# A graph network's incidence build: integer hot rows for two source blocks from one 96-row product, and low one-hots matched by 16 numbers of two words

## The edit

Each row of `stack` now stands for a pair of source blocks: six kinds of rows instead of three (a bit of the lane and the place of the target, each times 1, the pair number and its square), interleaved in 96 partitions. One product with 400 columns gives, for 16 groups, 25 numbers that ScalarE casts to 32-bit integers, whose four bytes hold what two FP16 patterns held. Products go from 294 with 392 columns to 147 with 400, casts from 147 of 784 elements to 147 of 400. The low one-hots are matched against 16 numbers instead of 32, and the second operation writes two words for each. The decoding gets more operations (some on ScalarE), the tables sent through memory are twice as large, and the stack arrives by one transfer a tile instead of three. The diff is cut to its core; operations that only make constants, and the new order of waits, are left out.

```diff
-HOT_RING = 4
+HOT_RING = 2
...
-    rtab = nc.dram_tensor("rows_table", [ROWS, 3, WIDE], FP16, kind="Internal").ap()
+    rtab = nc.dram_tensor("rows_table", [ROWS, KINDS, WIDE], FP16, kind="Internal").ap()
...
-    hots = sb("hots", [128, HOT_RING, USTEPS, HPITCH], FP16)
+    hots = sb("hots", [128, HOT_RING, BSTEPS, QUADS], I32)
...
+        return min(STEPS * (u // 2 + 1) + (0 if u == 0 else 2 + u % 2), BLOCKS * STEPS)
...
+    def send_first_rows(eng, part):
+
+        for stage, (rows_made, count) in enumerate(((exact_ready, 1), (early_rows_ready, 1), (rows_ready, 1))):
+            k = 2 * stage + part
+            eng.wait_ge(rows_made, count)
+            eng.dma_start(stack[k:96:KINDS, 0, 0], rows[0:16, k]).then_inc(first_in[0], 16)
+        for k in range(part, KINDS, 2):
+            eng.dma_start(stack[k:96:KINDS, 0, 1], rows[16:32, k]).then_inc(first_in[1], 16)
...
+            sp.dma_start(stack[0:96, 0, 2:PER_TILE],
+                         rtab[32:ROWS].rearrange("(j i) k e -> (i k) j e", i=16)).then_inc(stack_in, 16)
...
-                    p(nc.gpsimd.tensor_tensor(out=rows[:, 1], in0=q_rows[:], in1=rows[:, 0], op=ALU.mult))
+                    pool.wait_ge(exact_ready, t + 1)
+                    p(nc.gpsimd.tensor_tensor(out=rows[:, 2:4], in0=rows[:, 0:2], in1=pairs_twice, op=ALU.mult))
                 else:
-                    nc.gpsimd.tensor_tensor(out=rows[:, 2], in0=q_rows[:], in1=rows[:, 1],
+                    nc.gpsimd.tensor_tensor(out=rows[:, 4:6], in0=rows[:, 2:4], in1=pairs_twice,
                                             op=ALU.mult).then_inc(rows_ready, 1)
...
-            nc.vector.memset(stack[0:96], 0.0).then_inc(stack_zeroed, 1)
...
+            v(nc.vector.tensor_scalar(curve[:, 2], curve[:, 1], square, level, ALU.mult, ALU.add))
+            v(nc.vector.tensor_scalar(curve[:, 1], curve[:, 0], line, 2.0, ALU.mult, ALU.mult))
+            v(nc.vector.tensor_tensor(out=curve[:, 3], in0=curve[:, 1], in1=curve[:, 2], op=ALU.add))
+            nc.vector.tensor_tensor(out=select[:].rearrange("p (w v) -> p w v", w=WORDS),
+                                    in0=curve[:, 3].unsqueeze(1).to_broadcast([96, WORDS, PAIRS]),
+                                    in1=mask[:].unsqueeze(2).to_broadcast([96, WORDS, PAIRS]),
+                                    op=ALU.mult).then_inc(select_ready, 1)
...
+            def save_p(t):
...
+                nc.vector.tensor_scalar(p_ints_wide, fine_low[t], 127, 0x4300, ALU.bitwise_and,
+                                        ALU.bitwise_or).then_inc(p_saved, 1)
+                nc.vector.tensor_scalar(lane_wide, fine_low[t], 128, 7, ALU.bitwise_and,
+                                        ALU.logical_shift_left).then_inc(bits_ready, 1)
+                dve.wait_ge(bits_ready, 2 * t + 1)
+                nc.vector.tensor_scalar(lane_bits, lane_bits, 4096.0, None, ALU.add).then_inc(bits_ready, 1)
+                dve.wait_ge(bits_ready, 2 * t + 2)
+
+            def weigh(t):
+                save_p(t)
+                dve.wait_ge(place_ready, 2 * t + 1)
...
+                v(nc.vector.scalar_tensor_tensor(rows[:, 0].bitcast(U16), distance, 4.0, lane_bits, ALU.is_le, ALU.mult))
+                dve.wait_ge(place_ready, 2 * t + 2)
+                nc.vector.tensor_tensor(out=rows[:, 1], in0=rows[:, 0], in1=place, op=ALU.mult).then_inc(exact_ready, 1)
+
+            def decode_first():
+                weigh(0)
+                dve.wait_ge(exact_ready, 1)
+                dve.wait_ge(pairs_ready, 1)
+                nc.vector.tensor_tensor(out=rows[:, 2:4], in0=rows[:, 0:2], in1=pairs_twice, op=ALU.mult).then_inc(early_rows_ready, 1)
+                dve.wait_ge(early_rows_ready, 1)
+                nc.vector.tensor_tensor(out=rows[:, 4:6], in0=rows[:, 2:4], in1=pairs_twice, op=ALU.mult).then_inc(rows_ready, 1)
...
-                                        raw.unsqueeze(2).to_broadcast([128, TILE_LOWS, 2]), 0x73, None, ALU.bitwise_and)
-                v(nc.vector.tensor_scalar(quarter, raw, 12, None, ALU.bitwise_and))
-                nc.vector.tensor_scalar(lanes[t % 2].bitcast(I32), quarter, float(1 << 24), 132.75 * 2.0 ** 23, ALU.mult,
-                                        ALU.add).then_inc(keys_made, 1)
-
-            def match_quads(b):
+                                        raw.unsqueeze(2).to_broadcast([128, TILE_LOWS, 2]), 0x63, None, ALU.bitwise_and)
+                nc.vector.tensor_scalar(lane, raw, 12, 8, ALU.bitwise_and, ALU.logical_shift_left).then_inc(lane_split, 1)
+                nc.vector.tensor_scalar(word, raw, 16, None, ALU.bitwise_and).then_inc(lane_split, 1)
+                dve.wait_ge(lane_split, 2 * t + 2)
+                pair_of = lanes[t % 2].bitcast(I32)
+                nc.vector.tensor_scalar(pair_of, word, 65535.0 / 16, 1.0, ALU.mult, ALU.add).then_inc(lane_shifts, 1)
+                dve.wait_ge(lane_shifts, t + 1)
+                nc.vector.scalar_tensor_tensor(pair_of, lane, float(0x4280), pair_of, ALU.add,
+                                               ALU.mult).then_inc(keys_made, 1)
...
-                key = keys[:, steps, :].unsqueeze(2).to_broadcast([128, LSTEPS, QUADS // 2, 2])
+                key = keys[:, steps, :].unsqueeze(2).to_broadcast([128, LSTEPS, HEADS // 2, 2])
                 val = (iota_ps.rearrange("e (v t) -> e v t", t=2).unsqueeze(1)
-                       .to_broadcast([128, LSTEPS, QUADS // 2, 2]))
+                       .to_broadcast([128, LSTEPS, HEADS // 2, 2]))
...
-                lane = lanes[tile % 2][:, j * LSTEPS:(j + 1) * LSTEPS].unsqueeze(2).to_broadcast([128, LSTEPS, QUADS])
-                nc.vector.tensor_tensor(out=low_words[b % LOS_RING], in0=matches[b % 3].rearrange("e (s v) -> e s v", v=QUADS),
-                                        in1=lane, op=ALU.mult).then_inc(los_ready, 1)
+                mine = lanes[tile % 2].bitcast(BF16).rearrange("e (s w) -> e s w", w=2)[:, j * LSTEPS:(j + 1) * LSTEPS]
+                heads = matches[b % 3].rearrange("e (s v) -> e s v", v=HEADS)
+                nc.vector.tensor_tensor(out=low_words[b % LOS_RING], in0=heads.unsqueeze(3).to_broadcast([128, LSTEPS, HEADS, 2]),
+                                        in1=mine.unsqueeze(2).to_broadcast([128, LSTEPS, HEADS, 2]),
+                                        op=ALU.mult).then_inc(los_ready, 1)
...
-                for bank, (u, k) in enumerate(slots(m)):
...
-                    ins = nc.tensor.matmul(diff[m % 2][:, bank, 0:HALF],
-                                           stack[0:80, t % 2, j, k * 128:(k + 1) * 128],
-                                           select[0:80, i * HALF:(i + 1) * HALF], start=True, stop=True)
-                ins.then_inc(diff_ready, 1)
+            def weigh_hots(s):
+                (b, k), (t, j) = divmod(s, STEPS), divmod(s // STEPS, PER_TILE)
+                if s >= 4:
+                    pe.wait_ge(weights_ready, s - 3)
...
+                nc.tensor.matmul(diff_bank(s), stack[0:96, t % 2, j, k * 128:(k + 1) * 128], select[:],
+                                 start=True, stop=True).then_inc(diff_ready, 1)
...
-                pe.wait_ge(weights_ready, pairs_of(u))
+                pe.wait_ge(weights_ready, STEPS * (u // 2 + 1))
...
-                nc.scalar.activation(bass.AP(to.tensor, to.offset, [to.ap[0], [step, 2], [STEPS * HPITCH, 8], [1, BLOCKS]]),
-                                     diff[m % 2][:, :, 0:HALF].rearrange("p i (g v) -> p i g v", v=BLOCKS),
-                                     ACT.Relu, scale=BOTH / EDGE_UNIT).then_inc(weights_ready, 1)
+            def find_targets(t):
+                act.wait_ge(fine_in[t][1] if t < 2 else later_in[1], 16 * max(t - 1, 1))
+                if t > 0:
+                    act.wait_ge(exact_ready, t)
+                nc.scalar.activation(distance_ends, fine_ends[t], ACT.Abs, bias=centre[:, 0, t:t + 1])
+                for k in range(2):
+                    ins = nc.scalar.activation(distance[:, 128 + 64 * k:192 + 64 * k], fine[t][:, 1, 128:192], ACT.Abs,
+                                               bias=centre[:, 1 + k, t:t + 1])
+                ins.then_inc(place_ready, 1)
+                nc.scalar.activation(place_wide, fine_wide[t][1], ACT.Identity, bias=offset[:, t:t + 1]).then_inc(place_ready, 1)
+
+            def save_weights(s):
+                b, k = divmod(s, STEPS)
+                act.wait_ge(diff_ready, s + 1)
+                if b >= HOT_RING:
+                    act.wait_ge(slab_ready, 2 * (b - HOT_RING + 1))
+                nc.scalar.activation(hots[:, b % HOT_RING, k:BSTEPS:STEPS, 0:PAIRS], diff_bank(s).rearrange("p (i v) -> p i v", v=PAIRS),
+                                     ACT.Relu, scale=2.0 ** 14).then_inc(weights_ready, 1)
```

More of the change, by code:

```diff
@@ L59 @@
 PITCH1 = 128
-HPITCH = 56
+QUADS = 28
+KINDS = 6
+PAIRS = 25
+MIDDLE = 12
+CURVE = WORDS * PAIRS
+NEAREST = 7
 PIECE = 7
-HALF = 8 * (Q - 1)
-COLS = HALF + Q - 1
 UNITS = 2 * BLOCKS
@@ L146, in fast_path @@
```

(108 more changed lines are left out.)

111 lines of the change are left out of this document (45 added, 66 removed).

## The program it belongs to

```python
def conv(x, W1, W2, src, dst, n):            # n = 12500, ids are below 6250
    deg_out = clip(segment_sum(ones, src), 1.0)
    deg_in = clip(segment_sum(ones, dst), 1.0)
    norm = rsqrt(deg_out[src] * deg_in[dst])
    msg = (x[src] @ W1 + x[src] * x[dst] @ W2) * norm[:, None]
    return x @ W1 + segment_sum(msg, dst)

h = maximum(layernorm(x), 0.0)
h = relu(conv(h, W1_1, W2_1, src, dst))
h = conv(h, W1_2, W2_2, src, dst)
return x + h
```

## Where the time went without the edit

| what | value |
|---|---|
| median of three runs | 486.43 us |
| profiled execution: its own time, and its span | 485.56 us, 483.7 us |
| busy TensorE, VectorE, ScalarE, GpSimd | 97%, 84%, 51%, 32% of the span |
| first and last product of the build (L1094) in the chain of waits | 23.23 us, about 179 us |
| granted TensorE clock | 1.00 in every window |

### Its profile

The page is one execution under the profiler, slowest core; times in us unless marked ns, Lnnn a source line. Parts: engine busy times, 40 slices in busy tenths (PEclk is TensorE's granted clock), DMA queues, the critical chain, the costliest instruction groups (busy, mean ns, idle before and its releaser), DMA issues.

```text
span 483.7 us, 19998 instructions
## 1 busy us (share of the span) xinstructions
PE 467.9 (97%) x8037; PEld 439.7 (91%) x8037; DVE 405.1 (84%) x1152; ACT 247.5 (51%) x701; POOL 153.1 (32%) x380
## 2 busy tenths in 40 slices
PE   5789999999999999999999999999999999999996
PEld 5678888888888889999999999999999999999995
DVE  6989999888899728888888888887988888888884
ACT  1399999999999965433334343342111111111111
POOL 3531433334346301445544555442111111100110
PEclk9999999999999999999999999999999999999999
DMA  3329302121110000011111111100000200020011
GB/s 72 94 70 140 79 19 64 28 58 48 35 42 17 3 5 5 3 25 23 26 25 28 27 24 25 25 20 2 3 2 3 46 2 3 3 46 2 3 28 22
DMA packets 34041, 14.47 MB, mean 30 GB/s; under 512 B 30272, under 2 KB 32624, under 8 KB 33949
## 3 DMA queue, kind: packets, MB, share of 16 engines
q1 hardware_dynamic: 32559, 11.03, 11.0%
q0 software_dynamic: 672, 2.01, 1.5%
q10 hardware_dynamic: 718, 0.16, 0.2%
HBM read 6.28 MB, written 3.76 MB: 21 GB/s over the span
## 4 chain that ended last, share of the span: by engine, by line
PE 93%; DVE 3%; DMA 1%; ACT 1%; issue 1%; DVEq 0%; ACTq 0%
PE diff L1191 35%; PE slab L1094 22%; PE iota_bank L1191 17%; PE diff L1076 10%; PE diff L1147 2%; DMA prev_i<-in_dst_dram 1%; PE diff L1143 1%; PE diff L1045 1%; PE diff L1156 1%; PE turn_t L1123 1%; PE slab L1123 1%; ACT hots L1241 1%; PE diff L1188 1%; PE slab L1191 1%; PE iota_bank L1156 1%
## 5 line engine op out<-in xcount | busy, mean ns | idle before, releaser
L1094 PEld LDWEIGHTS slab<-hots,los 128*128 128x128 fp8e4 x2352 | 115.7, 97 | 13.2
L1094 PE MATMUL slab<-hots,los 128*128 128x98 fp8e5 x2352 | 121.2, 208 | 0.0
L1241 ACT ACTIVATE hots<-diff 128x784 f16<-128x784 f32 x147 | 118.9, 853 | 4.6 <-PE diff L1076 4.6
L1191 PE MATMUL diff<-late,mixed 128*128 128x128 f16 x1567 | 99.7, 219 | 0.0
L658 POOL TENSOR_TENSOR work<-work,h 128x64 f32<-128x64 f32 x97 | 31.4, 324 | 202.4 <-DVE work L943 202.4
L1191 PEld LDWEIGHTS diff<-late,mixed 128*128 128x128 fp8e4 x1567 | 94.4, 99 | 0.4
L1191 PE MATMUL diff<-los,mixed 128*128 128x129 f16 x1470 | 90.1, 220 | 0.0
L1191 PEld LDWEIGHTS diff<-los,mixed 128*128 128x128 fp8e4 x1470 | 84.7, 98 | 0.0
L1076 PE MATMUL diff<-select,mixed 80*128 80x392 f16 x294 | 65.3, 329 | 2.3 <-ACT hots L1241 2.3
L851 DVE TENSOR_SCALAR mixed<-words 128x400 int32<-128x400 int32 x192 | 64.1, 374 | 0.0
L1249 ACT ACTIVATE words<-slab 128x441 uint16<-128x441 f32 x98 | 59.8, 610 | 1.4 <-PE slab L1094 0.9
(11 more groups left out here) (203 smaller groups left out, 583.4 us busy)
## 6 DMA issues: line engine op xcount, KB each, us to landing
x_sb<-in_x_dram SPq DMA_DIRECT2D x4, 384.0 KB
rows_table<-rows SPq DMA_DIRECT2D x6, 252.0 KB, 2.4
mixed<-rows_table SPq DMA_DIRECT2D x18, 84.0 KB, 3.1
out_dram<-x_sb SPq DMA_DIRECT2D x8, 128.0 KB
los<-in_dst_dram SPq DMA_DIRECT2D x1, 750.0 KB
work<-mixed SPq DMA_TRANSPOSE x40, 2.3
p_table<-p_rows_sb SPq DMA_DIRECT2D x12, 28.0 KB
out_dram<-x_sb SPq DMA_DIRECT2D x4, 80.0 KB
```

The lines of the kernel that those rows point to most:

```text
L1094: ins = nc.tensor.matmul(to, lows[u // 2 % LOS_RING][:, u % 2 * ULOWS + low], pairs, start=(step == 0), stop=(step == USTEPS - 1), skip_gr ...
L1191: ins = nc.tensor.matmul(bank(n)[:, 0:width], tiles[home(n)][:, q], parts[:, q, 0:width], start=(q == 0), stop=(q == BLOCKS - 1))
L1241: nc.scalar.activation(bass.AP(to.tensor, to.offset, [to.ap[0], [step, 2], [STEPS * HPITCH, 8], [1, BLOCKS]]), diff[m % 2][:, :, 0:HALF].r ...
```

## Timing with the edit

Faster: a run takes 2.8% less time than it did.

| | median | runs |
|---|---|---|
| before | 485.99 us | 5 (485.65 to 486.73) |
| changed | 472.98 us | 5 (469.04 to 479.42) |
| ratio | 0.9715 | 95% interval 0.9683 to 0.9747 |

The change takes 13.0 us off the median. The changed kernel varies far more from one execution to the next than the one before. Its profiled execution was the slowest of the five (479.42 us), so a second profile of the same kernel (470.12 us, span 468.3 us) is read beside it.

The account below looks back on a forecast made before the run. TensorE set the pace, ScalarE close behind; after the change VectorE was to limit at about 2.8 us a block. 49 x 0.36 = 17.6 us less, opening and later layers even: 486.4 - 18 = 468 us, between 461 and 476.

Parts of the forecast that it names:

- A block's work on TensorE falls from 3.16 to about 2.67 us: In the build, three of a block's six hot-row products leave TensorE, whose columns grow only from 392 to 400: 0.49 us less.
- VectorE becomes the limit at about 2.8 us a block: In the build, VectorE needs 2.6 us a block on average; engines this close, with small rings between, give about 2.8 us.
- a fall of 0.17 was counted: VectorE's load per block: 2.77 us, less 0.37 for the shorter match, plus 0.2 for longer decoding and key making.
- The rival of the prediction: Second low operation runs at 2.1 instead of 1.48 us: VectorE 3.3 us a block, about 493 us; chance of slower 0.04.
- ScalarE is no limit, even with four more short operations a tile: In the build, a 400-element cast takes 0.58 us; a block's three free 0.8 us, outweighing four short operations added per tile.
- The opening is even: Opening chain: more small VectorE operations and transfers, but a memset and half the `select` product go; counted as even.
- The layers behind the build are unchanged: After the build, the layers were forecast to stay as they were, with no time gained or lost.
- the 0.13 us a block held back for VectorE: Build blocks were forecast at about 2.8 us for VectorE's closeness, though TensorE's work falls to about 2.67 us.

## Looking back

### Why the prediction was right, and where it was wrong

The kernel went from 485.99 to 472.98 us where 468 us were forecast, between 461 and 476. The direction and the main cause were right: TensorE set the pace of the build, and three of six hot-row products of a block are gone, so that a block takes 2.67 us instead of 3.16. With only the new low one-hots, put into the kernel before, the time did not change (486.20 us, ratio 1.0009, interval 0.9998 to 1.0021); with only the new hot rows the kernel took 476.15 us, ratio 0.9810 (0.9791 to 0.9829).

One question stays open. In blocks 10 to 30 of the kernel before TensorE was busy all of 66.39 us, so it could not have gone faster; but ScalarE was busy all of them too, and the same edit halved its casts. Whether ScalarE alone would have held the old pace was not tried. That the new pace is TensorE's is read from its sum, 2 x 1.08 + 3 x 0.17 = 2.67 us, and from the window of 119 to 161 us of a second profile of the changed kernel, where TensorE alone is full (busy us of TensorE, its weight loads, VectorE, ScalarE, GpSimd):

```profile
119.00:161.00 42.00, 42.00 (x806) 38.60 (x807) 35.24 (x46) 37.72 (x81) 21.76 (x32) 1.00 0.12 31
```

- **A block's work on TensorE falls from 3.16 to about 2.67 us.** It did, to 2.67 us, in 40 of 49 blocks of one profile. The Trainium skill, "TensorE: Matmul & The Clock Gate", section "Back-to-back issue gap", gives the columns over 2.4 GHz plus 2.5 ns for isolated products, an estimate of 169 ns for 400 columns by my arithmetic. The hot-row products stand singly or in twos between units of 24 others, and the chain of waits shows 0.17 us for one, so the trace agrees.
- **VectorE becomes the limit at about 2.8 us a block.** This step failed, although its 2.8 came close to the mean of 2.79 in blocks 10 to 30. VectorE was busy 58.03 of 58.68 us there, but with each tile's gathers issued two units earlier the same blocks took 57.60 us, so it had not been what held them. Its low one-hots lay 1.9 us ahead of TensorE at block 10 and 5.7 us at block 31, and 3.4 and 5.0 us with the earlier gathers, so it kept up, if with little to spare. VectorE came last only around the start of the second tile, at block 8, where its one-hots were ready 0.1 us before their product. Its load fell by 0.09 us a block in blocks 10 to 30 (2.85 to 2.76), where a fall of 0.17 was counted. With the old low one-hots put back, and the new hot rows kept, the build ended 3.6 us later; 2.8 of these fell on two blocks with stretches at half clock, and the rest came by way of late decoding and not of late one-hots. The rival of the prediction, that the second low operation would take 2.1 us, did not come true: it took 1.48 us as before. The Trainium skill, "VectorE: DVE Perf Modes", section "Why PSUM operands drop a tier", caps such a 16-bit operation with an operand in PSUM at two elements a cycle; the trace agrees, as 640 elements more cost 0.33 us (0.47 against 0.81 us), or 0.52 ns each, which is two in a cycle of the 0.96 GHz that the page states.
- **ScalarE is no limit, even with four more short operations a tile.** This failed as well. Its casts were even shorter than I took them (0.52 us, not 0.58), but a tile's four operations stand in its queue ahead of the cast that saves a unit's result and lets TensorE go on, and the first of them waits for a gather that is issued late. Blocks 10, 17, 24 and 31, which have a tile's decoding beside them, took 3.2 to 4.9 us instead of 2.67, 4.5 us too much together in the second profile; with the gathers issued two units earlier all of them took 3.2 us, 2.4 us less over three tiles, and 0.5 us each remained, which are the operations themselves. The Trainium skill, "ScalarE: Activation LUTs", section "What ACT_TABLE_LOAD costs", gives 186 ns plus 0.833 ns an element with immediate scale and bias, and 93 ns more for a bias by partition; by that the 400-element cast is 519 ns, where the trace has 518.
- **The opening is even.** This failed too, by 3.3 us in one profile and by 6.2 in the other. The first product came 1.9 us later (25.0 against 23.1 us; why was not followed), and the third block waited for rows on their way through memory, whose two transfers of 360 KB took 3.6 and 5.2 us in the first profile, and 3.6 and 3.5 us in the second. In the blocks 0 to 9 only 3.5 us were saved in one profile and 0.9 in the other, where ten times 0.49 us were due. With the third block's rows sent directly the wait went away and another came at the second tile (blocks 5 and 7); with the second tile decoded earlier too these ten blocks fell from 30.8 to 30.1 us, but then block 12 waited 1.3 us for the third tile's rows, and the build ended only 0.5 us earlier (163.2 against 163.7 us).
- **The layers behind the build are unchanged.** Nearly true of one profile (304.6 us, 304.8 before) but not of all: in the other they took 310.1 us, with TensorE waiting for transposing transfers, and 305.0 to 306.3 us with an edit of the build alone. The sum put this at nothing, and its cause is open.

So the error of 5 us is two errors that partly cancel. The blocks gave 24.0 us rather than the 17.6 I counted, as the 0.13 us a block held back for VectorE were not needed: 6.4 us too little. What I counted as nothing took 8.8 us: the later start (1.9 us), the opening and the tile waits (5.7 us net) and 1.2 us at the end of the build. That leaves 2.4 us; 2.2 us more come from the median, which lies above the execution of the second profile, and the rest is rounding. That the time fell inside the range is therefore in part luck: the mechanism of the gain was right, the one named as the next limit was not.

The two profiles lie 9.3 us apart in their spans, of which the slow transfers make 5.5 us and the first ten blocks, with two stretches at half clock, 2.6 us. Whether the same makes the spread of 10 us over all executions was not shown.

### What to carry to other kernels

When the engine that sets the pace loses work, count again what was hidden below its old pace: each tile's few operations on an engine with an in-order queue, the gather they wait for, and the first transfers. Here they took back 7.6 of the 24.0 us that the steady blocks gave. A wait removed alone may only come back at the next thing prepared in the same way: it took two edits before the opening got shorter, and then the third tile waited. And an engine that shows 99% busy is not for that reason the limit: read how long before its use each of its results is ready, and whether that lead shrinks or grows, or bring forward something else and see whether the stretch gets shorter.

### What the runs showed of the hardware

The granted clock fell to half, 1.2 of 2.4 GHz, three times in the opening of one execution of the changed kernel, each time after TensorE had stood idle for 2.0 to 2.5 us. In another execution of the same kernel, whose clock record begins only at 15.9 us, it did not fall from there on in the build, though gaps of 1.2 and 2.5 us followed. With the gathers issued earlier it fell at 24.6 us, where the longest gap had been 1.3 us since full clock was granted at 14.4. At half clock a unit of products takes 1.99 instead of 1.08 us, as in the chain of waits of the first profile:

```profile
32.77 1.99 PE slab L1126 x24
```

The Trainium skill, "TensorE: Matmul & The Clock Gate", Part 1, ties the half clock to preceding idleness of TensorE; the trace agrees with that, but the gap alone did not decide it here.

Transposing transfers of one and the same shape, each waiting for the last, landed after 2.3 us in most cases and after 3.0 to 4.4 us in 10 to 18 of 40, in each of the eight profiles, the kernel before among them. With a mean of 2.72 us (kernel before) TensorE did not wait for them in its steps of 2.9 us, and with 2.96 us it waited 4.4 us in all.
